# Layer 1: VectorE's one-hots of an entry at lag 3 instead of lag 4

### Which function is being tuned?

```python
w = relu(edge_attr @ fc1_w1 + fc1_b1) @ fc1_w2 + fc1_b2        # 320 weights for each edge
s, v = s0[dst], v0[dst]
path_a = einsum('ei,eij->ej', s, wa)
path_b = einsum('eic,ec,eij->ej', v, sh1, wb) * 3 ** -0.5
msg = (path_a + path_b) * (NS + NV) ** -0.5                     # 16 values for each edge
node1 = segment_sum(msg, src, N) / max(count, 1)                # src is not sorted
```

### What was edited?

In layer 1's order of VectorE, `find_which` has lag `after + 3` where it had `after + 4`. Its place in the order of the steps, the number and form of instructions, the buffers and all other engines' orders stay. Layer 0 keeps `after + 4`.

```diff
                     else:
                         pipelined(dve, [(after + 6, add_block), (0, along_products), (3, without_middle), (0, along_sums), (1, reduce),
-                                        (0, multiply_first), (after + 4, find_which), (2, without_high), (0, multiply_second)])
+                                        (0, multiply_first), (after + 3, find_which), (2, without_high), (0, multiply_second)])
```

### What did one profiled run look like?

One profiled execution on the slowest core, in us unless ns is written; L12 is line 12 of the kernel. 1 busy time (PEld: TensorE's weight loads), 2 busy tenths in 40 slices (PEclk: granted clock), 3 DMA queues, 4 the chain that ended last, 5 costly groups with the idle time before them and its releaser, 6 DMA issues. The chain is left out here.

```text
span 14849.2 us, 332398 instructions
## 1 busy us (share of the span) xinstructions
PE 10017.7 (67%) x70369; PEld 5823.3 (39%) x70370; DVE 10943.5 (74%) x24695; ACT 7260.7 (49%) x20881; POOL 9027.3 (61%) x9389
## 2 busy tenths in 40 slices
PE   3888777877775367655555555555357777777776
PEld 2545555555554244333333333333223333333332
DVE  7889999999997566666666666666667777777776
ACT  0656777777776444444444444444633333333332
POOL 0777666666663077655555555555157777777775
PEclk9999999999997588777777777777578888888887
DMA  1333333333332233222222222222122222222221
GB/s 73 90 87 101 103 103 103 103 102 103 103 103 76 58 64 61 58 52 52 52 52 52 52 53 52 53 52 52 38 41 40 40 40 40 40 40 40 40 40 31
DMA packets 1487782, 942.28 MB, mean 63 GB/s; under 512 B 780995, under 2 KB 1395115, under 8 KB 1486267
## 3 DMA queue, kind: packets, MB, share of 16 engines
q1 hardware_dynamic: 1187672, 796.44, 23.0%
q0 software_dynamic: 300000, 144.60, 5.5%
HBM read 729.67 MB, written 210.18 MB: 63 GB/s over the span
## 5 line engine op out<-in xcount | busy, mean ns | idle before, releaser
L1192 POOL DMA_INDIRECT sorted<-payload_1w,dest_1w x3125 | 3012.9, 964 | 2299.7 <-ACT payload_1w L1342 1475.5
L1192 POOL DMA_INDIRECT sorted<-payload_0w,dest_0w x3125 | 3034.5, 971 | 1301.4 <-issue 819.7
L761 POOL DMA_INDIRECT rows_2w<-x_tab,idx_2w x3125 | 2956.8, 946 | 1345.5 <-issue 952.5
L1237 PE MATMUL ps_w_1w<-w_sb,hid_1w 128*128 128x320 f32 x6250 | 2806.9, 596 | 215.9 <-DVE prod_1w L1423 195.9
L810 PE MATMUL ps_w_2w<-rel_parts,onehot_2w 128*128 128x272 bf16 x9375 | 1927.6, 323 | 990.9 <-DVE prod_2w L1005 934.3
L1237 PE MATMUL ps_w_0w<-w_sb,hid_0w 128*128 128x320 f32 x6250 | 2056.8, 461 | 339.3 <-DVE prod_0w L1423 271.6
L1237 PEld LDWEIGHTS ps_w_1w<-w_sb,hid_1w 128*128 128x128 f32 x6250 | 1483.5, 258 | 822.3 <-issue 392.2
L1282 PE MATMUL ps_block_1w<-got_1w,which_1w 128*128 128x48 bf16 x8750 | 419.4, 202 | 2017.4 <-DVE which_1w L1489 1354.6
L871 ACT ACTIVATE in_window_2w<-distance_2w,ones 128x640 f32<-128x640 f32 x625 | 517.3, 828 | 2314.7 <-PE ps_sum_2w L826 2314.5
L1005 DVE TENSOR_TENSOR prod_2w<-ps_w_2w,rows_2w 128x544 f32<-128x544 f32 x1250 | 1032.1, 861 | 605.0 <-DMA rows_2w<-x_tab,idx_2w 590.2
L1325 ACT ACTIVATE rows_1w<-ps_in_1w 128x160 f32<-128x160 f32 x625 | 189.7, 303 | 2627.0 <-PE ps_in_1w L1224 2558.4
(11 more groups left out here) (301 smaller groups left out, 16666.7 us busy)
## 6 DMA issues: line engine op xcount, KB each, us to landing
got_0w<-sorted SPq DMA_DIRECT2D x875, 120.0 KB
targets_0w<-short SPq DMA_DIRECT2D x625, 160.0 KB
targets_1w<-short SPq DMA_DIRECT2D x625, 160.0 KB
types_2w<-short SPq DMA_DIRECT2D x625, 160.0 KB
feat_0w<-eaT SPq DMA_DIRECT2D x625, 120.0 KB
hidden<-hid_0w SPq DMA_DIRECT2D x625, 120.0 KB
hid_1w<-hidden SPq DMA_DIRECT2D x625, 120.0 KB
got_1w<-sorted SPq DMA_DIRECT2D x875, 65.0 KB, 1.8
```

The costliest lines, as they stand in the source:

```text
L761: nc.gpsimd.indirect_dma_start(out=rows[:, u, g, :], out_offset=None, in_=table, in_offset=bass.IndirectOffsetOnAxis(ap=idx[:, u, frm, g:g ...
L1192: nc.gpsimd.indirect_dma_start(out=table, out_offset=bass.IndirectOffsetOnAxis(ap=dest[:, u, g:g + 1], axis=0), in_=payload[:, u, g, :], i ...
L1237: mm = nc.tensor.matmul(ps_w[:, g, 0:W], hid[:, u, g * P:(g + 1) * P], w2_sb[:, layer, :], start=True, stop=True)
```

### How fast was the old version?

| what | value |
|---|---|
| median of 3 runs | 14855.57 us (14854.53 to 14862.04) |
| the profiled execution's own time | 14851.04 us |
| its span | 14849.2 us |
| busy: PE, DVE, ACT, POOL | 67%, 74%, 49%, 61% |
| messages of layer 1 are reduced (L1440) | from the window 5000 to 5200 us to the window 10400 to 10600 us |
| layer 1, 5400 to 5600 us (no entries yet): busy PE, DVE, ACT, POOL | 137.73, 135.20, 87.64, 151.83 us of 200 |
| layer 1, 7600 to 8600 us (with entries): busy PE, DVE, ACT, POOL | 590.42, 615.10, 432.90, 527.38 us of 1000 |

### What was predicted before the run?

The prediction took a ring of waits, no full engine, to bound layer 1 with entries. Terms 1.2, 0.5 and 0.2 us were summed as 1.9 to 2.0; 485 x 1.97 = 955 us gave 13,900 us, range 13,700 to 14,150.

### Did it help?

The edit saved 5.5% of the run time.

| | before | changed |
|---|---|---|
| median | 14855.05 us | 14037.16 us (14034.06 to 14039.53) |
| ratio | | 0.9449, 95% interval 0.9432 to 0.9465 |
| span of the profiled execution | 14849.2 us | 14037.7 us |
| mean granted clock of TensorE, whole span | 0.841 | 0.869 |

818 us are gone. From VectorE's first step on a block of layer 1 to the start of layer 1's last reduction the two traces measure 4378.6 and 3576.8 us (worked out from the instructions' start times): 802 us less. The stretch from layer 1's first reduction to there (892.4 and 891.7 us) stays, and so, within 8 us, do the draining of the last entries, when no group is left to work on (344.8 and 336.8 us), and all that follows (4063.5 and 4062.3 us).

The account below looks back on a forecast made before the run.

Parts of the forecast that it names:

- a ring of waits: Layer 1 with entries: VectorE, TensorE and ScalarE wait on each other in turn, 9.1 us a group; no engine is full.
- TensorE then sums it in its idle time and waits for multiply_first alone: TensorE's sum_block in layer 1: one-hots (1.2 us a group) and block ahead of the weights (0.5 us) leave the waits.
- The granted clock, another 0.2 us: TensorE's weights and window in layer 1: less idle lifts the clock from 0.77 towards 0.82, saving 0.2 us a group.
- 1.97 us: Gain a group in layer 1 with entries, used for about 485 groups: 955 us in all.
- its three terms, 1.2, 0.5 and 0.2: Gains in us a group in layer 1: one-hots 1.2, sum_block ahead of the weights 0.5, faster weights and window 0.2.
- the likeliest case: Whole kernel: 13,900 us; faster by over 0.2% had chance 0.93.
- The codes from which VectorE makes the one-hots are ready a round earlier: VectorE's one-hots in layer 1: codes are made a round ahead, so VectorE should not wait for them.
- the slower outcome: VectorE waits for codes in mid-order, 0.8 us in each of 485 groups: 15,240 us; slower by over 0.2% had chance 0.03.

### Why the prediction held, and where it was off

**The main cause.** Each round works on one group of edges and, 140 groups behind, on one slot of the sorted entries; five slots make a turn. In the kernel before, once entries came, the time of a group was a ring of waits: VectorE's first product and one-hots, TensorE's block of an entry and its first weights and window, ScalarE's split, VectorE again. The change lets TensorE sum a block whose one-hots are a round old. In four rounds of five it then does so in idle time, and one-hots and block leave the ring. A group went from 9.1 to 7.5 us over some 485 groups; the stretch with entries is 802 us shorter, of 818 in all. Two runs show the cause: with the one-hots left alone and TensorE's block (and VectorE's add of it) put a round later the kernel took 13979.0 us, and with the old order and only the clock lifted, by matmuls in TensorE's idle time, it took 14652.26 us.

**What bounds the kernel there**: a ring of waits and no engine. Right. VectorE, the busiest, worked 615 us of 1000 before and 752 after; TensorE's wait for the one-hots (412.4 us of 1500) vanished.

**"TensorE then sums it in its idle time and waits for multiply_first alone"** (VectorE's first product), worth 1.2 us of one-hots and 0.5 us of block a group: this step was off. It holds for the ring in four slots of five, which take 6.5 to 7.0 us. In slot 0 the block needs the PSUM bank that the block before it still fills, and VectorE's add, which frees it, stands at the head of VectorE's next round; slot 0's round went only from 11.3 to 10.5 us. By the traces (means over 7000 to 9200 us) the part of the ring from the end of the first product to the first weights went from 2.06 to 0.71 us a group: 1.35 us gained, not 1.7. With the change and VectorE's add a round earlier as well, slot 0 took 6.1 us and the kernel 13636.73 us. The wait could be read in the kernel before: its row for the block named two releasers, the one-hots with 412.4 us and the add's line with 197.7 us, and the prediction followed only the first.

**The granted clock, another 0.2 us**: too small. The clock rose from 0.77 to 0.85, not 0.82; from the first weights' start to the window's the ring took 0.41 us less (1.97 to 1.56), the passing on of the window's rows 0.04 us less. The run with matmuls in idle time had 0.86 and the old ring, and gained 219 us, 219 / 485 = 0.45 us a group. In the traces the clock has two levels, 1.0 and 0.5, 2.4 and 1.2 GHz. Here is the same work, three matmuls of the weights (two records each), at either level in the changed kernel (timeline, then windows inside the two):

```profile
8001.33 1.86 PE L1237 MATMUL ps_w_1w<-w_sb,hid_1w 128*128 128x320 f32 x6
...
8008.66 3.57 PE L1237 MATMUL ps_w_1w<-w_sb,hid_1w 128*128 128x320 f32 x6 [1.10 <-DVE prod_1w L1423]
```

```profile
8001.40:8003.00 1.60, 1.60 (x10) 1.06 (x7) 0.03 (x1) 1.40 (x7) 0.00 (x0) 1.00 0.20 42
8009.00:8012.00 3.00, 3.00 (x6) 1.66 (x6) 2.77 (x6) 2.30 (x5) 2.39 (x3) 0.50 0.07 14
```

The slow ones come behind waits of 2.41 and 1.10 us. Of the weights' records from 7000 to 9200 us, 54% began at the low level before and 32% after. The Trainium skill, "TensorE: Matmul & The Clock Gate", Part 1, says that a monitor sets the clock by how busy the engine has lately been and that it has these two states; the traces agree, with 0.433 and 0.741 us as the medians of one record, and with the clock that rose to 0.86 when idle time was filled.

**What nobody reckoned with**: 0.12 us a group given back (1.58 to 1.69), from ScalarE's taking of the rows to VectorE's next subtraction. The one-hots now run beside TensorE's work and not ahead of it. In one of the two rounds of five in which VectorE makes two entries' one-hots it therefore comes last itself: there this piece grew from 1.27 to 1.86 us, and the subtraction starts with no idle time before it.

**The sum**: 1.35 + 0.41 + 0.04 - 0.12 = 1.68 us a group, times 485 = 815 us: 655 from the ring and 218 from the clock, less 58. The prediction used 1.97 us, though its three terms, 1.2, 0.5 and 0.2, add up to 1.9; the 0.07 between them are 34 us. The bank's wait cost the forecast more than the clock gave it; 14,037 us lies in the range (13,700 to 14,150), 137 us above the likeliest case.

**The codes from which VectorE makes the one-hots are ready a round earlier**: right. No wait of VectorE on `code_1w` appears in the changed kernel from 7500 to 9000 us; so the slower outcome, in which VectorE waits for them in each group (15,240 us), did not come.

### What carries over to other kernels?

Where no engine is full, draw the ring of waits and ask of each step whether what it needs could be a round old; moving either the producer or the consumer by one round does the same. Read every releaser of a wait, not the greatest alone: a second one with a fixed share of the rounds (here one in five) is a buffer whose turn doesn't fit, and it stays when the first is taken away. A gain of the steady loop can be lost in the draining, where the same order runs without the work that hid the wait: with VectorE's add a round earlier and the one-hots left alone, the loop's stretch became 172 us shorter and the draining 186 us longer, and the kernel took as long as before. Measure each stretch by itself.

### What did the runs show of the hardware that was not expected?

Useless matmuls made the kernel faster. Two of the weights' form in each of four rounds of five, in time in which TensorE only waited, raised the granted clock from 0.77 to 0.86 (6600 to 7600 us), brought the mean of a record of the weights from 611 to 541 ns, and the kernel from 14871.09 to 14652.26 us.
